# Ten of sixteen narrow matmuls taken out of a two-layer transformer kernel

**Profile.** How to read it: one execution, slowest core, us unless ns; L and a number is a source line. 1 busy time by engine, 2 the same in 40 slices (tenths; PEclk the granted TensorE clock), 3 DMA queues, 4 the chain that set the end, 5 groups by cost and what they waited for, 6 DMA issues and landing times.

```text
span 427.4 us, 9035 instructions; the slowest of 8 cores (421.0 to 427.4 us)
## 1 busy us (share of the span) xinstructions
PE 397.4 (93%) x3179; PEld 321.0 (75%) x3179; DVE 324.2 (76%) x776; ACT 269.3 (63%) x551; POOL 133.7 (31%) x135
## 2 busy tenths in 40 slices
PE   0899999988799999999999999999999999899995
PEld 0777997656657777798888788877897776778893
DVE  2696999959997999875759778897698895643463
ACT  6354776663467687556766399965477676176670
POOL 3122670016101085132322363016362100317560
PEclk9999999989996999999999999999999999999999
DMA  8959667655925900127799845910765400326531
GB/s 205 322 169 253 162 179 178 186 188 138 307 84 131 268 8 3 51 64 231 243 292 269 266 120 165 290 31 2 208 147 155 102 2 3 98 76 194 174 100 43
DMA packets 33211, 65.23 MB, mean 153 GB/s; under 512 B 4272, under 2 KB 5040, under 8 KB 33168
## 3 DMA queue, kind: packets, MB, share of 16 engines
q1 hardware_dynamic: 33168, 64.67, 53.0%
HBM read 56.51 MB, written 3.53 MB: 140 GB/s over the span
## 4 chain that ended last, share of the span: by engine, by line
PE 73%; DVE 13%; DMA 5%; issue 3%; ACT 2%; POOL 2%; SPq 0%; DVEq 0%; ACTq 0%
PE ps L67 15%; PE ps L69 14%; PE ps L68 14%; PE ps L774 7%; PE ps L792 6%; PE ps L795 5%; PE ps L748 5%; DMA sb_raw<-main 4%; DVE sb_shift L1014 2%; PE ps L681 2%; PE ps L763 2%; DVE sb_raw L851 1%; DMA sb_ctx_raw<-ctxt 1%; DVE sb_res L1078 1%; PE ps L752 1%
## 5 line engine op out<-in xcount | busy, mean ns | idle before, releaser
L1246 POOL TENSOR_TENSOR sb_w_lo_parts<-sb_raw,sb_w_hi_parts 128x512 fp32r<-128x512 f32 x76 | 99.3, 1325 | 219.1 <-ACT sb_w_hi_parts L1099 219.1
L1099 ACT ACTIVATE sb_w_hi_parts<-sb_raw 128x512 fp32r<-128x512 f32 x112 | 66.4, 628 | 22.3 <-DMA sb_raw<-main 18.1
L1190 ACT ACTIVATE sb_pt<-ps 125x448 f32<-125x448 f32 (+1 forms) x128 | 61.6, 548 | 15.4 <-PE ps L774 11.3
L1014 DVE TENSOR_REDUCE sb_shift<-ps 112x1 f32<-112x376 f32 x128 | 61.5, 541 | 6.7 <-PE ps L748 6.4
L67 PE MATMUL ps<-sb_xh,sb_w_hi_parts 128*128 128x224 f32 x224 | 62.6, 280 | 3.0 <-POOL sb_xl L1269 2.3
L69 PE MATMUL ps<-sb_xh,sb_w_lo_parts 128*128 128x224 f32 x224 | 61.4, 274 | 0.0
L68 PE MATMUL ps<-sb_xl,sb_w_hi_parts 128*128 128x224 f32 x224 | 61.4, 274 | 0.0
L67 PEld LDWEIGHTS ps<-sb_xh,sb_w_hi_parts 128*128 128x128 f32 x224 | 42.9, 192 | 6.8 <-issue 5.0
L774 PE MATMUL ps<-sb_qst,sb_kstc 99*125 99x224 f32 (+1 forms) x256 | 43.1, 288 | 3.1 <-ACT sb_qst L1182 2.7
L68 PEld LDWEIGHTS ps<-sb_xl,sb_w_hi_parts 128*128 128x128 f32 x224 | 42.9, 192 | 0.6
L69 PEld LDWEIGHTS ps<-sb_xh,sb_w_lo_parts 128*128 128x128 f32 x224 | 43.0, 192 | 0.0
(11 more groups left out here) (134 smaller groups left out, 877.5 us busy)
## 6 DMA issues: line engine op xcount, KB each, us to landing
sb_raw<-main SPq DMA_DIRECT2D x160, 256.0 KB, 4.6
sb_kstc<-sb_srck SPq DMA_DIRECT2D x48, 93.8 KB, 3.5
sb_kstc<-kflat SPq DMA_DIRECT2D x12, 375.0 KB, 7.2
sb_raw<-ctxw SPq DMA_DIRECT2D x16, 256.0 KB, 7.2
kflat<-sb_srck SPq DMA_DIRECT2D x4, 750.0 KB, 6.1
sb_ctx_raw<-ctx SPq DMA_DIRECT2D x2, 768.0 KB, 10.1
sb_ctx_raw<-ctxt SPq DMA_DIRECT2D x6, 250.0 KB, 6.7
sb_row_bias<-rows SPq DMA_DIRECT2D x4, 256.0 KB, 5.5
```

What stands on the lines that cost most here:

```text
L1014: dve.tensor_reduce(shift[:, u // 4, u // 2 % 2, to:to + 1], b[0:TP, 0:HALF], AX.X, ALU.max).then_inc(s.max_free, 1)
L1099: act.activation(split_chunk(c)[0], raw(i), ACT.Copy).then_inc(s.w_hi, 1)
L1190: act.activation(probs(p, g, c)[:, j, :, :], bank(("s", p, g, c, j))[0:kp, 0:2 * N].rearrange("p (a n) -> p a n", a=2), ACT.Exp, scale=SCA ...
L1246: pool.tensor_tensor(lo, raw(i), f32(hi), ALU.subtract).then_inc(s.w_lo_pool, 1)
```

**Timings so far.**

- median of 3 runs: 428.72 us (426.73 to 432.43)
- profiled execution, its own time: 429.14 us
- profiled execution, span of the slowest core (6): 427.4 us
- spans of all cores: 421.0 to 427.4 us
- granted TensorE clock of core 6: 0.986 of full
- TensorE busy: 397.4 us (93%), 3179 matmuls
- VectorE busy: 324.2 us (76%)
- ScalarE busy: 269.3 us (63%)
- GpSimd busy: 133.7 us (31%)
- chain that ended last: TensorE 73%, VectorE 13%, DMA 5%
- narrow matmuls (L640): 16, median 383 ns each, at 3.5 to 387.7 us

**Reference program.**

```python
def layer0(x, emb, context, ...):                      # x (8, 224, 512), context (8, 750, 512)
    q, k, v = split(adaln(x, emb, ln1) @ qkv_w.T, 3)
    x = x + attn(rope(q), rope(k), v) @ sa_out_w.T
    q = rope(adaln(x, emb, ln2) @ q_w.T)
    k = rope(context @ k_w.T)                          # "fc", layer 0
    v = context @ v_w.T                                # "vc", layer 0
    x = x + attn(q, k, v) @ ca_out_w.T
    h = gelu(adaln(x, emb, ln3) @ ffn_w1.T + ffn_b1)
    return x + h @ ffn_w2.T + ffn_b2

def layer1(x, c, context, ...):
    # the same three blocks with gates and biases, no rope, context normalised; the last block is
    h = gelu(modulate(ln(x), shift_m, scale_m) @ W_mlp1 + b_mlp1)   # "u", phase 5
    return x + gate_m * (h @ W_mlp2 + b_mlp2)                       # "dn", phase 5
```

**Change tried.** The function narrow(e), which tells before which events the narrow matmul is issued, keeps only the six value projections of the context in layer 0 (vc, 0). The four before the key projections of the context in layer 0 (groups 0 and 1, both halves) and the six before the first slices of the feed-forward block of layer 1 (u, phase 5, f below 6) are gone, with the wait for the constant that goes with each. Nothing of the result's computation changes.

```diff
 def narrow(e):
 
-    if e[:2] in (("fc", 0), ("vc", 0)):
-        return int(e[0] == "vc" or e[2] < 2)
-    if e[:2] == ("u", 5):
-        return int(e[2] < 6)
-    return 0
+    return int(e[:2] == ("vc", 0))
```

**Effect.** New time over old: 0.9953, so close to no change.

The kernel with the change took 426.37 us (median of 21 runs, 424.59 to 450.3) beside 427.95 us for the kernel before in the same rounds (425.9 to 432.43): ratio 0.9953, 95% interval 0.9932 to 0.9974, so 2.0 us faster by the ratio. The profiled execution took 425.73 us.

A forecast was written before the change was run, and what follows sets the result against it. The prediction took TensorE to set the time in the last stage; 2.5 us from five u matmuls plus 0.5 us from the front made 3.0 us off 428.72, or 425.7 us, range 422.5 to 429.5.

The forecast's parts named there:

- The price of one, read from a seam: Narrow matmul between u tiles of the last stage: 0.72 us where two ordinary steps take 0.22, so each costs 0.50 us.
- Only a third of the front's 1.5 us reaches the end: Before layer 0's key projections: three narrow matmuls cost 1.5 us; with VectorE busy from 45 to 90 us, 0.5 us counts.
- The one in the idle time gives nothing: Before the first u tile: 1.02 us of idle time waiting for xl follows this narrow matmul, so removing it saves nothing.
- a loss of clock is unlikely: Rival at the first u tiles: longer gap lowers the clock, 4 us more, end near 430 us; called unlikely, no own chance.

**Why the prediction was right, and which steps missed.**

The prediction was 425.7 us with a range of 422.5 to 429.5, faster within 2%. Measured were 426.37 us, a ratio of 0.9953 or 2.0 us, where 3.0 us were forecast. Total and direction were right, and so was the price of one narrow matmul. Two steps missed, in opposite directions, and that the total came near in spite of them is in part luck: measured once more, the same change gave 0.9901, or 4.2 us.

**The main cause.** The change takes out ten narrow dummy matmuls. Eight of them stood in gapless rows of TensorE, on the chain that ends last, and each cost 0.50 us there. Taking them out made the key projections of layer 0 1.5 us shorter (three of the eight) and the last stage 2.54 us (five). With only the front ones out the mean span of a core fell by 1.3 us, with only the u ones out by 2.1, and with the whole change, measured a second time, by 3.9 us (423.40 to 419.49, ratio 0.9901). That is the 4.0 us of the eight, to within the standard error of 0.4.

**The price of one, read from a seam: right.** The prediction took the distance between two ordinary matmuls around the narrow one, 0.72 us where two steps take 0.22, and not the 0.31 us that the chain gives to it. Five at 0.50 make 2.5; the last stage went from 46.03 us to 43.49.

**Only a third of the front's 1.5 us reaches the end: wrong.** The argument was that VectorE is busy for 43.09 of 45 us from 45 to 90 us. After the change it is busy for 43.50, and the saving went through: with the front ones alone out, the end of the first self-attention came 1.5 us nearer to the first matmul of the key projections (median of eight cores), and the cores ended 1.3 us earlier. A busy share of 96% tells that an engine has work, not that it couldn't have begun it earlier. The trace of before had the signs: from 25 to 45 us VectorE was busy for only 15.37 of 20 us while TensorE had no gap, and the chain of waits ran there from matmul to matmul until 43.08 us, and only then over to VectorE (busy time by engine, then two pieces of the chain):

```profile
25.00:45.00 20.00, 20.00 (x103) 15.36 (x103) 15.37 (x43) 11.22 (x18) 5.83 (x8) 1.00 0.75 183
...
42.95 0.13 PE ps L69
...
43.17 0.40 DVE sb_xm L938
```

The term should have been 1.5, not 0.5.

**The one in the idle time gives nothing, and a loss of clock is unlikely: half right.** The narrow matmul before the first u tile of the last stage costs no time. But the loss of clock did come on some cores. With that matmul in, and 1.02 us of idle time before the first u tile, none of 24 cores fell to 1.2 GHz behind it; with it out, and 1.33 us, 5 of 32 did; and with 2.15 us, made by leaving out four dummy matmuls more, 8 of 8. Each such core lost 1.6 us or more, once 4.7. The kernel ends with its slowest core, so one unlucky core in eight can set the time. That what TensorE does right before this tile matters is shown by the 8 of 8, and by the mean span over 12 runs, 2.0 us above that of the change; that the one narrow matmul matters is likely and not shown. With only it taken out of the kernel before the ratio was 1.0079 (1.0037 to 1.012), which speaks for it. With the change and that one narrow matmul kept the ratio was 0.992, no better than the 0.9901 of the change itself on another chip, which does not speak for it.

**Why 2.0 us and not 4.** In the trace of the first measurement, three of eight cores lost 1.7 to 3.7 us in the last stage and two lost 1.8 us in the value projections. Two of the three in the last stage are in part or wholly the half clock behind the idle time. The rest are stretches at a granted clock of 0.81, which none of the other seven traces shows. Over the runs of the change the mean clock of a core was 0.984 in the first measurement and 0.989 in the second, and the mean span 420.84 against 419.49 us; the 0.81 stretches of the one trace would make 1.1 us of that 1.35 (in the value projections 1.8 us on two cores and 0.4 on two, in the last stage about 2.2 on two, over eight). The whole difference lies on cores 0 to 3: they took 422.25 us on average in the first measurement (mean clock 0.980), against 419.44 for cores 4 to 7 (0.988), and one of them was the slowest core in 16 of the 17 runs counted; in the repeat the two halves took 419.07 and 419.91 us. So most of what is missing of the 4 us sits on the four cores of one die, at a slightly lower clock. Whether the denser row of matmuls brings this on or it belongs to the conditions of that measurement is open: of the kernel before, only one execution there has the spans and clocks of its cores (0.994 on average for cores 0 to 3).

The Trainium skill, "TensorE: Matmul & The Clock Gate", section "What's actually happening", says that the clock gate follows how busy the engine has been lately and that its window runs free of the kernel. That agrees with only 5 of 32 cores falling after the same 1.33 us of idle time, and, after the 2.15 us, with four of eight cores being at half clock by the first u matmul and four falling later.

**What to carry to other kernels.**

Price a small matmul in a dense row by the distance between its neighbours' starts, against the same number of ordinary steps, not by its duration. Before a dummy matmul is called free or useless, ask what it stands in: in the gapless rows here it cost 0.50 us, in the idle stretch it cost nothing and may have held the clock. Where the metric is the slowest of eight cores, look at how many executions have such a core: with the 1.33 us of idle time one core in six lost the clock, but three of four executions had at least one such core, and in two of them it was the slowest. Take dummy matmuls out by place and look at all eight cores; a busy share of a consumer is no reason by itself to write off a saving of its producer.

**What the hardware showed unexpectedly.**

- The narrow matmul streams 448 columns. Eight wide ones of 448 columns take 1.86 us together just before the last stage of the kernel before, at most 1.86 / 8 = 0.23 us each. Put between two tiles the narrow one costs 0.50 us. Its own step, from its start to the next matmul's, is 0.31 us; the rest is before its start (a step of 0.20 us instead of 0.11) and behind the next tile's first matmul (0.21 instead of 0.11).

```profile
369.68 1.86 PE L813 MATMUL ps<-sb_selector 128*128 128x448 f32 x8
```

- The clock can fall well after the idle time, in the middle of dense work. In layer 0 the same kind of wait for xl stands after the self-attention, before the next projection. On core 2 of the kernel before TensorE idled 1.31 us there and went on at full pace; with further idle times in between (0.75, 0.21 and 0.19 us) the clock fell nearly 8 us later, at 114.0 us, and stayed low until 120.9:

```profile
106.28 0.34 PE L67 MATMUL ps<-sb_xh,sb_w_hi_parts 128*128 128x224 f32 x1 [1.31 <-POOL sb_xl L1269]
...
114.00:117.00 3.00, 2.93 (x9) 2.01 (x9) 2.91 (x8) 2.72 (x5) 0.60 (x1) 0.51 0.68 226
117.00:120.00 3.00, 3.00 (x13) 2.94 (x12) 2.97 (x10) 0.23 (x1) 0.00 (x0) 0.50 0.05 16
120.00:123.00 3.00, 3.00 (x21) 2.59 (x21) 2.57 (x9) 1.39 (x2) 0.00 (x0) 0.86 0.09 17
```

- A half-clock stretch of this kind, somewhere between 68 and 92 us or between 103 and 136 us, shows on at least six of eight cores of every trace, and in five of the eight traces one or two cores have another between 202 and 223 us. Between the first self-attention and the value projections of layer 1 a core of the kernel before takes 141.9 to 145.1 us, though all cores run the same program; that spread of 3.2 us is as large as the gain of this change. From there to the first u tile all 64 cores of the eight traces take 138.98 to 139.14 us. What sets the spread off was not tried here.
